# The last addition of the rotary embedding on GpSimd in place of VectorE

### What is the reference?

```python
def rotate_half(x):
    x1, x2 = jnp.split(x, 2, axis=-1)
    return jnp.concatenate([-x2, x1], axis=-1)

def rotary_xpos(q, k):
    ...
    q = q * cos * scale + rotate_half(q) * sin * scale
    k = k * cos / scale + rotate_half(k) * sin / scale
    return (q, k)

def _layer(x, wqkv, qs, ksc, wo, lg, lb, w1, b1, w2, b2):
    h = shift_token(x)
    q, k, v = jnp.split(h @ wqkv, 3, axis=-1)
    ...
    q = l2norm(q) * qs
    k = l2norm(k) * ksc
    q, k = rotary_xpos(q, k)
    o = local_attention(q, k, v)
    ...
    x = x + o @ wo
    h = layernorm(shift_token(x)) * lg + lb
    a, g = jnp.split(h @ w1 + b1, 2, axis=-1)
    return x + (a * jax.nn.gelu(g, approximate=False)) @ w2 + b2
```

### What was edited?

The addition of the two halves of the rotation, one instruction of 128x1024 elements for each of 64 tiles, moves from VectorE's list to GpSimd's. VectorE signals its last product to GpSimd (`turned_halves`) and no longer waits for it itself; `rope_ok` is raised by GpSimd. To free a semaphore for this, the four loads of constants count on one semaphore instead of two.

```diff
-        ld_c, ld_s = sem("ld_c"), sem("ld_s")
+        ld_s = sem("ld_s")
...
+        turned_halves = sem("turned_halves")
...
-            sp.dma_start(rot, io["rot"]).then_inc(ld_c, 16)
-            sp.dma_start(qks[:]..., io["qks"]...).then_inc(ld_c, 16)
+            sp.dma_start(rot, io["rot"]).then_inc(ld_s, 16)
+            sp.dma_start(qks[:]..., io["qks"]...).then_inc(ld_s, 16)
...
         @block.gpsimd
                     g.tensor_tensor(rn[:, i % 2, t], n2[:, n % 2, 1], mhalf[:], ALU.pow).then_inc(nr_ok, 1)
+                if rotate(G):
+                    i, t = rotate(G)
+                    n = i * NT + t
+                    pool.wait_ge(turned_halves, n + 1)
+                    g.tensor_tensor(qk[:, n % 2], qk[:, n % 2], t2, ALU.add).then_inc(rope_ok, 1)
                 if row_stats(G) and row_stats(G)[1] == NT - 1:
...
         @block.vector
-            dve.wait_ge(ld_c, 2 * 16)
+            dve.wait_ge(ld_s, 4 * 16)
...
-            dve.wait_ge(ld_s, 2 * 16)
...
             def rope_two(i, t):
                 for s in range(2):
                     ins = v.tensor_tensor(t2[...], r[...], rots[...], ALU.mult)
-                ch.link(ins)
-                v.tensor_tensor(qk[:, n % 2], qk[:, n % 2], t2, ALU.add).then_inc(rope_ok, 1)
+                ins.then_inc(turned_halves, 1)
...
         @block.tensor
-            pe.wait_ge(ld_s, 2 * 16)
+            pe.wait_ge(ld_s, 4 * 16)
```

More of the change, by code:

```diff
@@ L2123, in _ @@
         def _(sp):
-            sp.dma_start(rot, io["rot"]).then_inc(ld_c, 16)
-            sp.dma_start(qks[:].rearrange("p l a b v -> p l (a b v)"), io["qks"].rearrange("l p a b -> p l (a b)")).then_inc(ld_c, 16)
+            sp.dma_start(rot, io["rot"]).then_inc(ld_s, 16)
+            sp.dma_start(qks[:].rearrange("p l a b v -> p l (a b v)"), io["qks"].rearrange("l p a b -> p l (a b)")).then_inc(ld_s, 16)
             sp.dma_start(ident[:], io["ident"]).then_inc(ld_s, 16)
```

### What did one profiled run look like?

How to read it: one execution, slowest core, us unless ns; L and a number is a source line. 1 busy time by engine, 2 the same in 40 slices (tenths; PEclk the granted TensorE clock), 3 DMA queues, 4 the chain that set the end, 5 groups by cost and what they waited for, 6 DMA issues and landing times. The chain is left out here.

```text
span 3442.6 us, 52953 instructions
## 1 busy us (share of the span) xinstructions
PE 3203.6 (93%) x18600; PEld 1842.5 (54%) x18600; DVE 2122.2 (62%) x6508; ACT 1721.5 (50%) x3315; POOL 559.6 (16%) x698
## 2 busy tenths in 40 slices
PE   7999999999998688889989757999999999999998
PEld 3455555555555433444444434566666666666665
DVE  3243343343346567787865637777777777777783
ACT  2243433434333267556665325566666666666652
POOL 0000000000002234444442212111111111111110
PEclk9999999999999799999999879999999999999999
DMA  4110101101100100000000021000000000001000
GB/s 186 56 57 16 64 31 53 62 34 41 56 13 13 54 36 8 10 15 15 13 10 13 11 85 70 17 24 22 24 27 23 23 24 29 28 29 32 23 23 30
DMA packets 77760, 120.76 MB, mean 35 GB/s; under 512 B 10083, under 2 KB 66088, under 8 KB 72376
## 3 DMA queue, kind: packets, MB, share of 16 engines
q1 hardware_dynamic: 77496, 117.37, 10.0%
HBM read 96.33 MB, written 16.83 MB: 33 GB/s over the span
## 5 line engine op out<-in xcount | busy, mean ns | idle before, releaser
L2604 PE MATMUL wps<-w_wqkv,w_hT 128*128 128x512 f32 x768 | 375.8, 613 | 3.0 <-DMA w_wo<-in_wwo 3.0
L2197 POOL TENSOR_TENSOR w_rn<-w_n,w_mhalf 128x16 f32<-128x16 f32 x64 | 186.4, 2912 | 1006.5 <-DVE w_n L2391 1006.5
L1174 POOL TENSOR_TENSOR b_routs<-b_rins,b_expo 128x4 f32<-128x4 f32 x88 | 90.1, 1026 | 1461.9 <-DVE b_rins L1394 1461.9
L2642 PE MATMUL wps<-w_xnT,w_w 128*128 128x512 f32 (+1 forms) x704 | 317.3, 593 | 2.6 <-DVE w_xnT L2454 1.4
L2225 ACT ACTIVATE w_pr<-w_sm,w_nmx,w_rn 128x256 f32<-128x256 f32 (+1 forms) x512 | 286.8, 566 | 1.1 <-DVE w_nmx L2372 0.3
L636 PE MATMUL ps<-xT,b_late 128*128 128x512 f32 x512 | 247.7, 606 | 4.1 <-DMA rb<-in_eb 4.1
L652 PE MATMUL ps<-hid,b_late 128*128 128x512 f32 x512 | 240.8, 593 | 0.0
L2642 PEld LDWEIGHTS wps<-w_xnT,w_w 128*128 128x128 f32 (+1 forms) x704 | 132.2, 188 | 151.6 <-issue 146.4
L1239 ACT ACTIVATE bb_pr<-ps 128x1024 f32<-128x1024 f32 x128 | 130.4, 1019 | 144.9 <-PE ps L1759 144.4
L292 ACT ACTIVATE hid<-ps,rb 128x512 f32<-128x512 f32 x128 | 88.0, 687 | 228.8 <-PE ps L636 228.5
L2604 PEld LDWEIGHTS wps<-w_wqkv,w_hT 128*128 128x128 f32 x768 | 132.0, 191 | 120.9 <-issue 120.9
(11 more groups left out here) (330 smaller groups left out, 6580.0 us busy)
## 6 DMA issues: line engine op xcount, KB each, us to landing
b_late<-in_ew SPq DMA_DIRECT2D x32, 1024.0 KB, 6.8
w_xa<-xs SPq DMA_DIRECT2D x16, 512.0 KB, 3.9
w_xin<-xs SPq DMA_DIRECT2D x64, 128.0 KB, 4.2
xT<-in_xT SPq DMA_DIRECT2D x8, 512.0 KB, 3.8
xres<-in_x SPq DMA_DIRECT2D x32, 128.0 KB, 2.3
x<-x1t SPq DMA_DIRECT2D x32, 128.0 KB, 1.7
b_mod<-ada SPq DMA_DIRECT2D x16, 256.0 KB, 3.3
xs<-bb_wb SPq DMA_DIRECT2D x8, 512.0 KB, 2.9
```

What stands on the lines that cost most here:

```text
L2197: g.tensor_tensor(rn[:, i % 2, t], n2[:, n % 2, 1], mhalf[:], ALU.pow).then_inc(nr_ok, 1)
L2604: ins = te.matmul(to, hT[:, i % 2, k, t * P:(t + 1) * P], wqkv[:, i // B, k, s * 512:(s + 1) * 512], start=(k == 0), stop=(k == KD - 1))
L2642: ins = te.matmul(to[0:n], w1[:, i // B, k, lo:lo + n], xnT[:, k], start=(k == 0), stop=(k == KD - 1))
```

### How long did it take before?

| what | us |
|---|---|
| median of 3 runs (3438.98 to 3442.88) | 3441.85 |
| the profiled execution's own time | 3444.42 |
| its span in the profile | 3442.6 |
| TensorE matmuls busy (93% of the span) | 3203.6 |
| VectorE busy (62%) | 2122.2 |
| ScalarE busy (50%) | 1721.5 |
| GpSimd busy (16%) | 559.6 |

### What did the forecast say?

TensorE was taken to set the pace in the last two layers, waiting for the rotated tile in nine places. Those waits (8 to 12 us) plus 1 or 2 us for tight tiles gave +11 us: 3453 us, range 3444 to 3466.

### Faster or slower?

Run time went up by 0.56%.

The changed kernel takes 3460.49 us (median of 4 runs, 3458.39 to 3462.42) against 3441.77 us before: 18.7 us more, a ratio of 1.0056 with a 95% interval of 1.0038 to 1.0073.

A forecast was written before the change was run, and what follows sets the result against it.

The forecast's parts named there:

- TensorE sets the pace in the full stretch, so VectorE's time buys nothing there: Last two layers, 2230 to 3300 us: TensorE is busy for all 1070.00 us, so time taken off VectorE gains nothing.
- GpSimd takes 2.0 to 2.4 us, the tile comes 0.9 to 1.3 us later: Each moved addition: 1024 columns estimated from GpSimd's shorter additions, plus about 0.1 us handover, against 1.22 us on VectorE.
- nine waits, each longer by that much, 8 to 12 us: Opening and once near the end: TensorE already waits for the tile, so nine times 0.9 to 1.3 us is lost.
- the full stretch, 1 or 2 us: Full stretch: 1.7 us of slack suffices for most tiles; a few with less may add 1 or 2 us.
- The way to the other side: Opening: it turns round VectorE's own queue, so nine turns each get up to 0.5 us shorter; about 3438 us.
- the forecast's main line: Opening: the addition is on the path through transposes, ScalarE's copies and squares, exponentials and next turn; ScalarE holds what follows.

### Why the direction was right, and what made the loss larger than the sum

The changed kernel lost 18.7 us (3441.77 to 3460.49 us, ratio 1.0056, interval 1.0038 to 1.0073). The forecast was 11 us, so the direction, the place and most of the mechanism held, while the sum missed one term and undersized another. That 3460.49 us still lies in the stated 3444 to 3466 us is owed to the width of that range: no term of it foresaw the clock.

**The main cause.** In the opening of the last two layers (from their first transposes to those of tile 8; a tile is 128 tokens, an item four tiles) one tile follows the other through a loop: products on VectorE, addition, TensorE's transposes, ScalarE's squares and exponentials, probabilities, and the next products. The addition lies in that loop, and on GpSimd it takes 2355 ns where VectorE took 1225. The opening lost 14.75 us, of 21.9 us that the two layers lost between the profiled executions. Shown by: with the additions of only ten tiles (0 to 7, 62 and 63) put back on VectorE, and 54 still on GpSimd, the kernel took 3444.94 us, 1.9 us more than before; and with the rotation made 1.33 us longer on VectorE alone, without GpSimd, it took 3470.08 us.

**Step: TensorE sets the pace in the full stretch, so VectorE's time buys nothing there.** Right. From 2230 to 3300 us TensorE was busy for 1069.39 of 1070 us after, as for 1070.00 before, and nothing was gained though VectorE was busy 24 us less in that stretch.

**Step: GpSimd takes 2.0 to 2.4 us, the tile comes 0.9 to 1.3 us later.** Right: 2.355 us, so 1.13 us later; the handover took 0.08 us, where on VectorE the addition had followed its product after 0.04. The Trainium skill, "GPSIMD Engine Reference", section 3.1, gives 4497 against 2293 ns for an addition of 2048 columns, 1.96 times; at 1024 columns this trace has 2355/1225 = 1.92 times and agrees.

**Step: nine waits, each longer by that much, 8 to 12 us.** Right as a size for the addition by itself: with TensorE kept busy in these waits by filler, transposes of the identity whose results are overwritten, the opening was 161.05 us long with the addition on GpSimd and 151.36 us with it on VectorE, 9.7 us for eight tiles, about 1.2 us each.

**The term that was missing: TensorE's clock.** The granted clock was taken as given. In the opening of the kernel before, from 2075.5 to 2209.5 us, it was 0.95; in the same part of the kernel after it was 0.86 (before, then after):

```profile
2075.50:2209.50 134.00, 108.42 (x740) 66.39 (x741) 107.89 (x343) 70.06 (x177) 24.61 (x9) 0.95 0.07 23
2067.50:2216.00 148.50, 117.19 (x737) 74.24 (x737) 104.90 (x334) 69.83 (x176) 45.35 (x18) 0.86 0.07 22
```

Behind waits of 3.85 to 4.40 us the eight transposes of tiles 4 to 7 took 1.97 us each time, at a granted clock of 0.5, the lower of the clock's two levels, 1.2 GHz; before, with waits of 2.41 to 3.83 us, they took 1.09 us (2.4 GHz) in tiles 4 and 5, 1.61 in tile 6 and 1.97 in tile 7. The length of the one wait does not settle the level: before, tile 5 kept 1.09 us behind 3.83 us, and tile 7 had 1.97 us behind 3.29 us. These matmuls are in the loop, so their time adds up. Filler transposes in the waits brought the changed kernel from 18.7 us to 12.9 us above before, and gave back 7.1 us of its opening; in the kernel before they gave 2.1 us. The difference, 5 us, is what the fallen clock adds to the change in the opening. That 9.7 and 5 us make up the 14.75 us is no check, as both are taken from the same four openings; the timelines give one. From tile 4's transposes to tile 5's it took 17.50 us before, 20.39 after and 18.71 after with filler; the sixteen transposes of tile 4 took 3.67 us after and 1.97 with filler, and these 1.70 us are the whole of the 1.68 us that the filler saved there. The other 1.2 us are the later tile.

**The term that was too small: the full stretch, 1 or 2 us.** From tile 8 to tile 61 it lost 3.6 us. The forecast took the slack of one tile, 1.7 us up to the load of its transposes' weights. The four tiles of an item have 1.03, 2.14, 1.60 and 1.57 us up to the first transpose, and the forecast had read the roomiest. One tile in four has less than the added time: it can use 0.97 us, as the transposes start 0.06 us behind the tile at best, and the tile comes 1.17 us later. So each item loses 0.21 us there, and 0.05 us in transposes that take 1.09 us in place of 1.04. The kernel with only these 54 additions on GpSimd bears this out: its stage is 3.3 us longer.

**The way to the other side fell.** It held that the opening turns round VectorE's own queue, so that freeing the queue shortens it. All waits of tiles 2 to 7 became longer, by 0.6 to 1.4 us, though VectorE was freed of the addition: what follows is held by ScalarE's squares behind the transposes, as the forecast's main line had it.

**The end** lost 3.55 us: 1.1 and 1.2 us at tiles 62 and 63 by the later tile, and 1.2 us behind tile 63's wait, where the transposes took 1.97 us in place of 1.09. With filler in this wait too the changed kernel took 1.09 us for them, and from their start to the last matmul group 82.4 in place of 84.0 us, so this part is the clock's as well.

The stage lost 21.9 us between the two profiled executions, and the medians differ by 18.7 us; the code ahead of the stage, which is unchanged, ended between 2047.80 and 2055.72 us in the profiled executions of the six kernels, so the stage's own times are the sharper comparison.

### What carries over to other kernels?

Moving work to an idle engine pays only if the work is not in the loop that sets the pace: look for the places where the busiest engine already waits for this very result, for there each added nanosecond counts, and read the slack of every tile of the period, not of one. Where such a wait grows, look up the granted clock of TensorE in that stretch and the length of the matmuls right behind the wait, because a slow restart is paid on top of the wait when those matmuls are in the loop.

### What did the runs show of the hardware?

VectorE did not get back all that was taken from it. Two small groups of its instructions became longer beside GpSimd's addition, those with both inputs in SBUF. The groups by line of the kernel before (busy us, mean ns), the same group after, and a stretch of the timeline after:

```profile
L2372 DVE SCALAR_TENSOR_TENSOR w_nmx<-w_mx,w_rn 128x4 f32<-128x4 f32 x128 | 20.8, 162 | 4.4
```

```profile
L2377 DVE SCALAR_TENSOR_TENSOR w_nmx<-w_mx,w_rn 128x4 f32<-128x4 f32 x128 | 58.4, 456 | 4.4
```

```profile
3023.23 2.36 POOL L2203 TENSOR_TENSOR w_qk<-w_qk,w_sq 128x1024 f32<-128x1024 f32 x1 [10.70 <-DVE w_sq L2413]
...
3023.06 0.69 DVE L2486 TENSOR_TENSOR w_yt<-w_xm,wps 128x512 f32<-128x512 f32 x1
3023.78 2.35 DVE L2487 TENSOR_TENSOR w_yt<-w_yt,w_xadd 128x512 f32<-128x512 f32 x1
```

The addition L2487 took 692 ns on average before and 2.35 us here: it starts inside GpSimd's addition and ends 0.54 us after that one's end at 3025.59. The tiny product L2377, 0.16 us alone, took up to 1.56 us, and each of the 57 times that it started inside GpSimd's addition it ended within 0.03 us of that addition's end. L2486, with one input in PSUM, and the masked scores, also read from PSUM, kept their length. So VectorE, which started second in all these places, stood still for the rest of GpSimd's instruction. The Trainium skill, "SBUF — State Buffer", section "SBUF: two separate sides", calls the port pair that both engines use an exclusive lock, held for a whole instruction by whichever starts first; these rows agree. It cost VectorE 37.6 us in L2377 (58.4 - 20.8 us) and 9.9 us in the six executions of L2487 that fell into such an addition, of the 78.4 us that the moved additions had taken. It is not what made the kernel slower: with the rotation 1.33 us longer on VectorE and nothing more on GpSimd the opening lost 16.5 us, without any of it.
